# One scan per chunk for the first 12,800 edges of a graph layer, with the edge weight as a float32 matmul

**Trace summary.** How to read it: one execution, slowest core, us unless ns; L and a number is a source line. 1 busy time by engine, 2 the same in 40 slices (tenths; PEclk the granted TensorE clock), 3 DMA queues, 4 the chain that set the end, 5 groups by cost and what they waited for, 6 DMA issues and landing times.

```text
span 1166.3 us, 25532 instructions
## 1 busy us (share of the span) xinstructions
PE 1001.1 (86%) x5881; PEld 521.2 (45%) x5977; DVE 855.9 (73%) x3187; ACT 526.1 (45%) x1820; POOL 794.5 (68%) x844
## 2 busy tenths in 40 slices
PE   7158849998998989989899899898998989995487
PEld 6135534443444444444444444443444444442255
DVE  6484007887887878878778787787887878885665
ACT  4321174544445542544436344544345542556522
POOL 7587604777677776777767767677676776775374
PEclk9655559999998989989999899898998989997599
DMA  7423102433333432433333333333333433333133
GB/s 300 136 88 102 45 0 73 126 116 113 113 113 111 124 116 92 122 115 118 109 106 116 116 117 107 108 116 114 109 115 109 121 118 92 115 115 99 60 97 102
DMA packets 65646, 127.73 MB, mean 110 GB/s; under 512 B 17666, under 2 KB 18691, under 8 KB 65555
## 3 DMA queue, kind: packets, MB, share of 16 engines
q1 hardware_dynamic: 38736, 74.96, 18.1%
q0 software_dynamic: 25120, 51.50, 17.4%
q10 hardware_dynamic: 1698, 0.46, 0.2%
HBM read 62.69 MB, written 60.95 MB: 106 GB/s over the span
## 4 chain that ended last, share of the span: by engine, by line
PE 64%; DVE 14%; issue 10%; ACT 4%; DMA 2%; POOL 2%; DVEq 2%; ACTq 0%; POOLq 0%; SPq 0%
PE ps L921 55%; DVE runm L675 4%; DVE gath L667 3%; PE ps L892 3%; PE ps L894 3%; PE ps L912 2%; POOL gath L373 2%; DVE hot L715 2%; ACT a_sign L478 2%; DMA gath<-m_tab,last_i 1%; ACT b_sign L480 1%; DVE code L706 1%; DVEq L667 1%; DVE stats L537 1%; DVE arena L658 1%
## 5 line engine op out<-in xcount | busy, mean ns | idle before, releaser
L355 POOL DMA_INDIRECT gath<-q_tab,src_idx x736 | 726.8, 988 | 313.2 <-issue 208.9
L921 PE MATMUL ps<-hot,arena 128*128 128x512 bf16 x3432 | 784.1, 389 | 42.3 <-DVE hot L715 37.9
L921 PEld LDWEIGHTS ps<-hot,arena 128*128 128x128 bf16 x3528 | 345.0, 100 | 452.6 <-DVE hot L715 43.8
L715 DVE TENSOR_SCALAR hot<-code 128x512 bf16<-128x512 bf16 x1176 | 299.3, 302 | 182.3 <-PE ps L921 173.8
L478 ACT ACTIVATE a_sign<-a_row,minus_a 128x129 bf16<-128x129 f32 x832 | 325.9, 392 | 207.4 <-PE ps L912 205.7
L675 DVE SCALAR_TENSOR_TENSOR runm<-runm,keep,gath 128x128 f32<-128x128 f32 x832 | 287.3, 345 | 23.5
L480 ACT ACTIVATE b_sign<-b_row,minus_b 128x50 bf16<-128x50 f32 x832 | 267.9, 322 | 0.0
L667 DVE SCALAR_TENSOR_TENSOR gath<-ww_b,w_sb,gath 128x128 f32<-128x128 f32 x736 | 238.8, 343 | 36.0 <-issue 30.0
L489 ACT COPY picked<-ps 128x512 f32<-128x512 f32 x24 | 14.0, 585 | 263.9 <-PE ps L921 263.9
L912 PE MATMUL ps<-b_sign,a_sign 128*128 128x50 bf16 x1664 | 61.3, 187 | 28.0 <-ACT b_sign L480 28.0
L912 PEld LDWEIGHTS ps<-b_sign,a_sign 128*128 128x128 bf16 x1664 | 58.8, 98 | 51.8 <-ACT b_sign L480 29.2
(11 more groups left out here) (105 smaller groups left out, 336.9 us busy)
## 6 DMA issues: line engine op xcount, KB each, us to landing
m_tab<-runm SPq DMA_DIRECT2D x208, 256.0 KB, 2.1
gath<-q_tab,src_idx POOLq DMA_INDIRECT x736, 2.6
src_rows<-in_src_by_chunk_dram SPq DMA_DIRECT2D x24, 256.0 KB
xs<-in_x_dram SPq DMA_DIRECT2D x7, 448.0 KB, 7.9
hT<-runm SPq DMA_DIRECT2D x7, 448.0 KB, 2.9
q_tab<-pm SPq DMA_DIRECT2D x7, 448.0 KB, 2.6
out_dram<-xs SPq DMA_DIRECT2D x12, 256.0 KB, 2.0
gath<-m_tab,last_i POOLq DMA_INDIRECT x49, 2.5
```

Source lines behind the costliest of these rows:

```text
L355: pool.indirect_dma_start(gath[:, s, j, :], None, q_tab, bass.IndirectOffsetOnAxis(src_idx[:, k:k + 1], 0)).then_inc(last_gathered[j] if i ...
L715: nc.vector.tensor_scalar(hot[:, t % RING, :], code[:, :], float(t), None, ALU.is_equal).then_inc(hot_made, 1)
L921: last = nc.tensor.matmul(ps_pick, pieces[:, t, k, :], hot[:, t % RING, :], start=t == 0 and k == 0, stop=t == NT - 1 and k == 2)
```

**Old kernel.**

- median of 3 runs: 1166.1 us (1161.4 to 1167.21)
- the profiled execution: its own time, its span: 1168.1 us, 1166.3 us
- PE (TensorE matmul) busy: 1001.1 us, 86%
- DVE busy: 855.9 us, 73%
- POOL (GpSimd) busy: 794.5 us, 68%
- ACT busy: 526.1 us, 45%
- granted TensorE clock, mean: 0.895
- moved by DMA: 127.73 MB, 110 GB/s

**Computes.**

```python
h = jnp.maximum(_layernorm(x, axis=-1), 0.0)
n, H = z.shape                      # z is h, n = 6250, H = 128
Wd, Ws, ww = (Wm[:H], Wm[H:2 * H], Wm[2 * H])
msgs = z[edge_dst] @ Wd + z[edge_src] @ Ws + edge_weight[:, None] * ww[None, :] + bm
agg = jax.ops.segment_max(msgs, edge_dst, num_segments=n)
...
hidden = jax.nn.relu(z @ W1a + agg @ W1b + b1)
x = x + hidden @ W2 + b2
```

**Patch.** The first 12,800 edges are taken out of the partition streams and form a stream of their own, of 25 chunks of 512 consecutive edges. For a chunk TensorE picks the rows as before, now with features on the partitions and the 512 edges along the free axis, and one float32 matmul with a single row of contraction adds weight times weight row into the same accumulation. DVE then makes the running maximum of the whole chunk in one scan, straight from PSUM; TensorE turns the result, ACT copies it and stores it. The other edges are 732 for each partition, in 183 slots of 4, all gathered, with 7 slots to a pass. The ring of 0/1 matrices grows from 7 to 14 and the accumulators from one to two. The p matmuls, without their 49 bias matmuls (DVE adds the bias now), move into chunks 1 to 7, and the signs of the first block of edges move behind chunk 0. The count uses 32 sign matmuls a chunk instead of 64, with one shift matmul at the end. The row loads of a chunk are issued by ACT, which also stores the chunk's rows.

```diff
--- before.py
+++ after.py
...
-SLOTS = 8
+SLOTS = 7
 PER_LOOP = G * SLOTS
-CH = -(-N_EDGES // (P * PER_LOOP)) * PER_LOOP
+H = 8
+CH = -(-N_EDGES // (P * 32)) * 32
 NE = P * CH
-LOOPS = CH // PER_LOOP
-HALF = SLOTS // 2
-FED = 3
-FED_FROM = 2
 EW = G * P
-RING = 7
+CHUNKS = 25
+NB = CHUNKS * EW
+JB = NB // P
+JA = CH - JB
+NSLOT = JA // G
+LOOPS = NSLOT // SLOTS
+REST = NSLOT % SLOTS
+RING = 14
...
-        ps_count = [ps[:, 2 + i, 0:NS] for i in range(2)]
-        ps_pick = ps[:, 4, :]
-        ps_rows = ps[:, 5, :].rearrange("p (j f) -> p j f", f=D)
+        ps_count = ps[:, 2, 0:NS]
+        ps_shifted = ps[:, 3, 0:NS]
+        ps_sel = ps[:, 0, 0:NT]
...
+        def row_of(flat, c):
+
+            return flat[bass.ds(c * EW, EW)].rearrange("(a n) -> a n", a=1).broadcast_to([P, EW])
+
+        def load_chunk(queue, c, half):
+
+            queue.dma_start(src_rows[:, half, :], row_of(src, c)).then_inc(rows_in[half], 16)
+            queue.dma_start(w_row[:, half, :], ew[bass.ds(c * EW, EW)].rearrange("(a n) -> a n", a=1)
+                            ).then_inc(rows_in[half], 16)
+            queue.dma_start(keep_rows[:, half, :], row_of(keep_tab, c)).then_inc(rows_in[half], 16)
...
-            def load_rows(i, half):
-
-                sp.dma_start(src_rows[:, half, :],
-                             src_by_chunk[bass.ds(i * PER_LOOP + FED * G, G), :].rearrange("(a j) p -> a (j p)", a=1)
-                             .broadcast_to([P, EW])).then_inc(src_rows_in[half], 16)
-
-            load_rows(FED_FROM, FED_FROM % 2)
-            load_rows(FED_FROM + 1, (FED_FROM + 1) % 2)
-
-            def edge_loop(i, half, rows):
+            sp.wait_ge(keep_b_made, 1)
+            sp.dma_start(keep_tab.rearrange("(p j) -> p j", p=P), keep_b[:, :]).then_inc(keep_b_stored, 16)
+            sp.wait_ge(keep_b_stored, 16)
+            load_chunk(sp, 0, 0)
+            load_chunk(sp, 1, 1)
+            sp.dma_start(wd[:, :], Wm[0:D, :]).then_inc(weights_in, 16)
+            sp.dma_start(bm_b[:, :], bm.rearrange("(a f) -> a f", a=1).broadcast_to([P, D])).then_inc(weights_in, 16)
+            sp.dma_start(b2_b[:, :], b2.rearrange("(a f) -> a f", a=1).broadcast_to([P, D])).then_inc(weights_in, 16)
+            sp.dma_start(w1a[:, :], W1[0:D, :]).then_inc(weights_in, 16)
+            sp.dma_start(w1b[:, :], W1[D:2 * D, :]).then_inc(weights_in, 16)
...
+                sp.wait_ge(edge_step, i * (OPS * SLOTS) + OPS * (s + 1))
+                sp.dma_start(m_rows[:, bass.ds(i * PER_LOOP + s * G, G), :],
+                             runm[:, s, :, :]).then_inc(m_stored[s], 16)
+
+            for s in range(SLOTS):
+                store_slot(0, s)
+            with sp.Fori(1, LOOPS) as i:
                 for s in range(SLOTS):
-
-                    sp.wait_ge(edge_step, i * (OPS * SLOTS) + OPS * (s + 1))
-                    sp.dma_start(m_rows[:, bass.ds(i * PER_LOOP + s * G, G), :],
-                                 runm[:, s, :, :]).then_inc(m_stored[s], 16)
-                    if s == 0 and rows:
-
-                        sp.wait_ge(code_made, i)
-                        load_rows(i + 3, half)
-
-            edge_loop(0, 0, False)
-            with sp.Fori(0, (LOOPS - 4) // 2) as k:
-                edge_loop(2 * k + 1, 0, True)
-                edge_loop(2 * k + 2, 1, True)
-            for i in range((LOOPS - 4) // 2 * 2 + 1, LOOPS):
-                edge_loop(i, (i + 1) % 2, i + 3 < LOOPS)
+                    store_slot(i, s)
+            for s in range(REST):
+                store_slot(LOOPS, s)
...
+            for n in range(NSLOT):
+                s = n % SLOTS
+                if n >= SLOTS:
+
+                    pool.wait_ge(edge_step, OPS * (n - SLOTS + 1))
+                    pool.nop(nofuse=True)
+                for j in range(G):
+                    k = n * G + j
+                    pool.indirect_dma_start(gath[:, s, j, :], None, q_tab,
+                                            bass.IndirectOffsetOnAxis(src_idx[:, k:k + 1], 0)
+                                            ).then_inc(last_gathered[j] if n == NSLOT - 1 else gathered[s], 16)
...
-            for s in range(HS):
-                act.wait_ge(h_kept[s], 16 * groups_in(s))
-            with act.Fori(0, NTG) as g:
-
-                nc.scalar.copy(h_fix[:, :], hT[:, bass.ds(g * (TG * P), TG * P)]).then_inc(h_fixed, 1)
-                act.wait_ge(p_made, g + 1)
-                nc.scalar.copy(pm[:, bass.ds(g * TG, TG), :],
-                               ps_p[:, 0:TG * D].rearrange("p (t f) -> p t f", f=D)).then_inc(p_taken, 1)
-
...
                 for j in range(H):
-                    nc.scalar.activation(a_sign[:, slot, j, 0:P + 1], a_row[:, :], ACT.Sign,
+                    nc.scalar.activation(a_sign[:, slot, j, :], a_row[:, :], ACT.Sign,
                                          bias=minus_a[:, bass.ds(b * H + j, 1)])
                     nc.scalar.activation(b_sign[:, slot, j, :], b_row[:, :], ACT.Sign,
                                          bias=minus_b[:, bass.ds(b * H + j, 1)]).then_inc(signs_made, 1)
...
-            def keep_picked(i, first=False):
-
-                act.wait_ge(hot_used, i * NT)
+            def keep_rows_of(c, half, first=False):
+
+                act.wait_ge(turned, c + 1)
                 if not first:
 
-                    act.wait_ge(fed_made, i - 1)
-                nc.scalar.copy(picked[:, :], ps_pick).then_inc(picked_kept, 1)
-
-            def edge_loop(i, first=False, last=False):
-                for k in range(BLOCKS):
-                    signs(i * BLOCKS + k, k % 2, first and k < 2)
-                if not first and not last:
-                    keep_picked(i)
-
-            edge_loop(0, first=True)
-            for k in range(BLOCKS):
-                signs(BLOCKS + k, k % 2)
-            keep_picked(1, first=True)
-            with act.Fori(2, LOOPS - 1) as i:
-                edge_loop(i)
-            edge_loop(LOOPS - 1, last=True)
+                    act.wait_ge(b_stored[1 - half], 16 * ((c + 1) // 2))
+                nc.scalar.copy(turned_rows[:, :, :], ps_rows[half]).then_inc(rows_kept, 1)
+                act.wait_ge(rows_kept, c + 1)
+                act.dma_start(m_tab[bass.ds(c * EW, EW), :].rearrange("(j p) f -> p j f", p=P),
+                              turned_rows[:, :, :]).then_inc(b_stored[half], 16)
+
+            def turn_h(g):
+
+                if g:
+                    act.wait_ge(p_made, g)
+                nc.scalar.copy(h_fix[:, :], hT[:, bass.ds(g * (TG * P), TG * P)]).then_inc(h_fixed, 1)
+
+            for s in range(HS):
+                act.wait_ge(h_kept[s], 16 * groups_in(s))
+            for c in range(CHUNKS + 1):
+                signs(BLOCKS * c, 0, c == 0)
+                signs(BLOCKS * c + 1, 1, c == 0)
+                if c:
+                    keep_rows_of(c - 1, (c - 1) % 2, c == 1)
+                    if c + 1 < CHUNKS:
+                        load_chunk(act, c + 1, (c + 1) % 2)
+                signs(BLOCKS * c + 2, 0)
+                signs(BLOCKS * c + 3, 1)
+                if c < NTG:
+                    turn_h(c)
 
 
...
+            split_group(0)
+            hot_code(0, 0, 1)
+            for g in range(NTG):
+                if g + 1 < NTG:
+                    split_group(g + 1)
+                hot_tiles(0, 0, range(g * TG, (g + 1) * TG), True)
...
+            def scan_chunk(c, half, arrivals, first=False):
+
+                dve.wait_ge(hot_used, (c + 1) * NT)
+                if not first:
+
+                    dve.wait_ge(scanned, c)
+                    if arrivals:
+
+                        dve.wait_ge(turned, c - 1)
+                nc.vector.tensor_tensor_scan(runT[:, half, :], keep_rows[:, half, :], ps_pick[half],
+                                             0.0 if first else runT[:, 1 - half, EW - 1:EW], ALU.min,
+                                             ALU.max).then_inc(scanned, 1)
+
+            def take_p(g):
+
+                dve.wait_ge(p_made, g + 1)
+                nc.vector.tensor_tensor(pm[:, bass.ds(g * TG, TG), :],
+                                        ps_p[:, 0:TG * D].rearrange("p (t f) -> p t f", f=D),
+                                        bm_b[:, :].rearrange("p (t f) -> p t f", t=1).broadcast_to([P, TG, D]),
+                                        ALU.add).then_inc(p_taken, 1)
+
+            def edge_pass(i, half, arrivals, made=True, first=False, turn_p=None, scan=True):
+
                 for s in range(SLOTS):
-                    edge_slot(i, s, first, fed and s == FED, last and s == SLOTS - 1)
-                    if first or last:
-                        continue
-                    if s == 0:
-                        hot_code(i, half, arrivals)
-                    hot_tiles(i, range(s * PART, min(NT, (s + 1) * PART)), not fed)
+                    edge_slot(i, s, first)
+                    if s == 0 and made:
+                        hot_code(i + 1, 1 - half, arrivals)
```

(265 more changed lines are left out.)

164 lines of the change are left out of this document (88 added, 76 removed).

**Predicted.** The stream was taken to become gather-bound. Along the gather queue, 1166 - 5 (four gathers fewer) - 50 (slot waits) - 27 (end behind the loops) is about 1084 us, range 1050 to 1130.

**Effect.** The edit saved 7.6% of the run time.

The kernel after takes 1076.99 us (median of 4 runs, 1075.43 to 1077.65) against 1166.18 us before (the median of four runs now, one more than above): a ratio of 0.9241, 95% interval 0.9213 to 0.9268, or 89.2 us less. The profiled execution took 1077.16 us, with a span of 1074.5 us and a mean granted TensorE clock of 0.949 (0.895 before).

A forecast was written before the change was run, and what follows sets the result against it.

The forecast's parts named there:

- the stream becomes gather-bound: In the chunk stream: TensorE needs about 35 us a chunk, below the gathers, each pass of 28 still over 35 us.
- The sum along the gather queue: On the gather queue: 1166 us less 5 for gathers, 50 for slot waits and 27 at the end, about 1084 us.
- Four gathers fewer: On the gather queue: 732 gathers instead of 736 give 5 us.
- Waits for slots: GpSimd's waits for a free slot, 90.4 us in all before, were to give 50 us.
- the one long wait: GpSimd's 43.2 us wait for a slot, while TensorE is at the position matmuls, was to shrink to about 20.
- the rest: GpSimd's other waits for a free slot, 47 us in all, were to shrink to about 20.
- The end: Behind the loops: last row store came 29 us after the last selection matmul; counts inside the stream take 27 us off.
- The price of the float32 matmul: In each chunk on TensorE: the float32 weight matmul costs under 1 us, by 0.36 us (half clock) of each narrow one.
- The way to the other side: TensorE, waiting for gathers and DVE scans, runs a fifth of chunks at half clock, ends near 1230 us; slower chance 0.04.

**Why the prediction was right.**

The forecast was 1084 us, 1050 to 1130; the kernel took 1077.0 us.

**The main cause.** TensorE's 49 position matmuls and 49 bias matmuls, and the signs behind them, used to stand in front of the first selection, at a granted clock of 0.50 from 71 to 172 us, while the gathers ran into full slots and stopped for 43.2 us. The change starts the selection at 48 us instead of 173. With nearly all position and bias matmuls left out of the kernel before, the time fell from 1166.2 to 1103.1 us: 63 of the 89 us, or 58 against the one run of that kernel on the same chip (1161.3). The gather queue's waits for slots fell by 64.5 us in that run, from 90.4 to 25.9; in the kernel after they are 23.3. So the rest of the earlier start, from 107 us to 48, left the gathers little more to gain. With this front put back into the kernel after, the time rose from 1077.0 to 1147.2 us, of which 60.8 us lie before the last gather.

**The second part.** 19.5 us come from the end, by the two traces; no run put the old end back by itself, though in the run with the front put back, where the counts and other work of DVE stand behind the last gather, this stretch grew from 78.4 to 88.2 us. Before, the last slots of edges waited behind the last signs and the counts: the last gather started at 1068.4 us and the last row was stored only at 1091.0. After, TensorE is through with its selection at 929 us, the counts are made at 976 to 979 us while gathers still run, and the store comes at 999.9 us, 3.8 us behind the start of the last gather.

**That the stream becomes gather-bound: right.** The forecast put TensorE at about 35 us a chunk and a pass of 28 gathers over 35; measured were 34.2 and 36.0 us. Without the float32 weight matmul (1.05 us of TensorE a chunk) the kernel took 1075.4 us, the same within its interval; with every fourth gather left out it took 1042.5 us. The queue has a lead of up to seven slots at the start and loses under 2 us of it a pass; DVE first waits for a gather near 750 us, and TensorE's last selection ends 67 us ahead of the last gather's start. The Trainium skill, "DMA: Bandwidth & Descriptors", section "SWDGE vs HWDGE vs iDMA", says that a GpSimd core runs code to compute the descriptors of such DMAs; the trace agrees as far as it goes, with GpSimd busy for 0.95 us on most gathers and 0.30 us from one to the next.

**The sum along the gather queue: right in total, with two terms off that partly cancel.** Four gathers fewer were to give 5 us, and the idle time put down to issue fell by 6.2. Waits for slots were to fall by 50 us and fell by 67.1. Of this, the one long wait was to shrink from 43.2 to 20 us, but no wait after is longer than 5.5, so that this gain was put 14.5 us too low; the rest was to go from 47 to 20 us and went to 17.8. The end was to give 27 us and gave 19.5. That term was taken from the last selection to the last store (29 us), where the queue's own end runs from the last gather: 22.6 us before, 3.8 after. That the total missed by only 7 us is in part luck: one gain was put too low (by 14.5 us) and the other too high (by 7.5).

**What the sum hid.** It went by the gather queue's waits, as if that queue had set the pace before as well. It had not: with the position matmuls left out of the kernel before, loops stayed at 37.1 us, and the first selection, the last one and the end all moved by about 65 us in the traces, and not by the 43.2 us of the long wait. TensorE set the pace before and the gathers do after. TensorE's last selection moved by 133 us, and the gathers kept the rest, so that only 92 us show in the span.

**The price of the float32 matmul.** It was to cost under 1 us a chunk, by the 0.36 us of a narrow one at half clock. But 0.36 us is one of the two records that each narrow matmul has; the whole takes 0.72 us. The wide one takes 1.05 us, in two records, and the scan on DVE 1.27 us for 512 columns. The matmul did not show in the time (1075.4 us without it); the scan was not taken out by itself.

**The way to the other side did not come.** TensorE was to fall to half clock in a fifth of its chunks by waiting for gathers and scans, which was to end near 1230 us; that number does not come out of its parts, since five times 32 us on top of 1084 is 1244 and on top of 1166 is 1326. From 300 to 700 us the granted clock was 1.00 (0.96 before), at 397.5 us busy of 400, and from 800 to 900 us, where DVE did wait for gathers, it was 0.98. The falls were in the kernel before: in each second loop TensorE waited some 3.3 us for its first 0/1 matrices, and the first 38 matmuls then took 10.9 us instead of 8.4, at a granted clock of 0.50 (1.2 of 2.4 GHz) in their first part and 1.00 in the rest. One such loop of the kernel before, and the next:

```profile
431.69 10.94 PE L921 MATMUL ps<-hot,arena 128*128 128x512 bf16 x38 [3.39 <-DVE hot L715]
...
469.01 8.37 PE L921 MATMUL ps<-hot,arena 128*128 128x512 bf16 x38 [0.37 <-DVE hot L715]
```

The Trainium skill, "TensorE: Matmul & The Clock Gate", section "What's actually happening", says that "the default state is throttled, and activity releases the throttle"; those rows agree, since the clock returned to 1.00 within the run of matmuls. The ring of 14 matrices covers most of this, yet going back to 7 in the kernel after cost only 3.7 us (1080.7, one run): a chunk of TensorE's then took 35.8 us, still under the gathers' 36.

**What to carry to other kernels.**

Where two engines need nearly the same time for a round, sum both from the first start to the last, with the lead that the buffers allow: here TensorE (37.1 us a loop) set the pace before, and a front of work ahead of its first loop cost its full length, while after the change the gathers (36.0 us a pass) took over and a third of TensorE's gain (41 of 133 us) did not show. The chain of waits does not decide such a tie: here it put 72% of the span on TensorE. Once the pace has gone to the other engine, cheaper work on the first is worth nothing: 26 us less of matmuls gave 1.6 us, within the noise. Work that the loop doesn't need, such as the position matmuls and the counts, goes inside the loop, and not in front of it or behind it.

**What the runs showed of the hardware that I had not expected.**

DVE's loop is written as two passes to a turn, and at the turn DVE does nothing for about 3 us that no other engine explains: 3.28 us in the kernel after, put down to issue.

```profile
509.35 0.62 DVE L726 SCALAR_TENSOR_TENSOR gath<-ww_b,w_sb,gath 128x128 f32<-128x128 f32 x2 [3.28 <-issue]
```

The kernel before has it too, in every second loop, ten times and 30.0 us in all, ahead of the waits that TensorE's clock fell in:

```profile
DVE gath L667 <- issue: 30.0, 10, 3.5
```

With the ring at 7 in the kernel after it was 2.91 us at the same place, and TensorE's wait and its slower matmuls came at the head of the chunk behind it, once in two chunks. That the jump back of the loop is the reason is inferred from its place alone; no run took the jump away.
